# Column projections: 192 channels as 96 + 96 with a row of ones, or as 128 and a doubled 64 with the bias added on the way out

## The chip, the core and the metric

One Trainium2 chip, of which the kernel uses one core. The metric is the device time in microseconds of one execution; a median of three is given. Engines are named as in the profile: PE (TensorE matmul), PEld (its weight load), DVE (VectorE), ACT (ScalarE), POOL (GpSimd), SP (the queue that issues most transfers).

## What is computed

```python
x: (1, 32, 64, 192)                       # B, S, L, D; 12 heads of 16 channels
q, k, v = split(x @ w_row.T + b_row)      # row attention: scores summed over S, softmax over L
out = layer_norm(x + row_out, g1, beta1)
q, k, v = split(out @ w_col.T + b_col)    # column attention
col_attn = softmax(einsum('bilhc,bjlhc->bhijl', q, k), axis=-2)      # over the 32 rows, for each l
col_out = einsum('bhijl,bjlhd->bilhd', col_attn, v)
out = layer_norm(out + col_out, g2, beta2)
# then a spectral mixing (Hartley transforms over S, L and D, two small block-diagonal
# mixings, a soft threshold, the transforms back), added to out
```

The change lies in the column part, from the transposes behind the first layer norm to the transposes ahead of the second.

## The kernel before

All five engines run hand-written programs that meet at semaphores; each engine runs its program in order. The stages are: row attention, first layer norm, column attention, second layer norm, transforms and mixing. Tokens are 2,048, in 16 tiles of 128 or in NCH = 4 chunks of 512.

**Row stage.** The values are projected with 128 channels as one matmul and the other 64 as a second one (`row_values`, lines 719 and 724). The 64 lie in both halves of the partitions, so that two such narrow matmuls, one on either half, work for two tiles of tokens. Queries and keys (lines 752 and 762) are done in the same way, with weights of 32 columns.

**First layer norm.** ACT and DVE normalise `x_nat` (tokens on partitions) tile by tile; PE turns it (line 848, per unit of two tiles first channels 0 to 95 of both, then channels 96 to 191), and ACT (line 567) and DVE (line 1203) write it with gain and shift to `x1t`: partitions 0 to 95, two slots of 96 channels. Partition 96 of slot 0 holds ones (a POOL memset, line 395), so that the 97th row of the weights adds the bias.

**Column stage.** PE follows the list `SCHEDULE`, and ACT and DVE run through the same list with their own part of each step:

- `qk a`: three matmul groups of 128 output rows by 512 tokens. For chunk 0 in fp32 (line 877, two matmuls each, every fp32 matmul is two records of the trace). For chunks 1 to 3 in fp32r with operands split into a leading and a trailing part (line 869, six records each: low weights times high x, high times low, high times high, for both halves of 96). ACT makes the leading part (`leading_bits`), POOL the trailing one (line 461, `x1_lo`). ACT copies the results out to `k0`, `qk1`, `q0` (line 525); SP then scatters `k0` and half of `qk1` into `kx` by 12 transfers (line 370).
- `v a`: values of two token tiles, two matmuls each (line 887); ACT copies them to `vx` in four pieces.
- `s a`: the scores (line 910, weights of 32 columns); DVE takes the maximum and subtracts, ACT takes the exponential, DVE transposes.
- `pv a`: attention times values (line 925, weights of 32 columns); DVE divides.
- `pot a`: PE turns the result (line 897, two groups of 96 channels); for sums 0 to 4 ACT copies it out and POOL adds `x1t` (line 486), for sums 5, 6, 7 DVE adds `x1t` straight from PSUM (line 1215).

Three PSUM banks go round among `qk`, `v` and `pot` (`ring_free`).

**Second layer norm and after.** PE turns the sums back (`transpose_sums`, line 932: 16 tiles by two halves of 96), DVE takes statistics, POOL the inverse root, ACT normalises to `z2`; PE runs the first transform over `z2` (line 953, 64 records) behind the transposes in its own program; ACT and DVE write that out, and the next transform (line 971) follows.

Of the kernel before, what the change touches and what calls it, by code (L numbers as in the profile page):

```python
# [26 lines left out]
CH = C // 2  # L27
# [19 lines left out]
COL_G1, COL_B1, COL_G2, COL_B2, COL_MB1, COL_MB20, COL_MB21, COLS = 0, 2, 4, 6, 8, 12, 16, 18  # L47
# [45 lines left out]
def build(nc, d, out):  # L93

    ctx = ExitStack()
    with ctx:
# [16 lines left out]
        w_qk = sb("w_qk", [CH + 1, 2, 2 * C])  # L113
# [3 lines left out]
        w_v = sb("w_v", [CH + 1, 2, C])  # L117
# [39 lines left out]
        w_hi, w_lo, x_split = cs["hi"][0:CH + 1], cs["lo"][0:CH + 1], cs["x"][0:CH + 1]  # L157
# [60 lines left out]
        def side(j, odd):  # L218
# [8 lines left out]
        LOADS = ["w_row_v", "w_row_qk", "row_bias", "row_v_bias", "parity", "ident", "w_qk", "w_v", "cols", "ln2_gb", "mix1_in", "mix2_in", "mix2t_in",  # L227
# [4 lines left out]
        x_biased, x1_ones, attn_zero, kx_zero, vx_zero = (  # L232
            sem(n) for n in ("x_biased", "x1_ones", "attn_zero", "kx_zero", "vx_zero"))
# [12 lines left out]
        cq_mm, cq_act, cv_mm, cv_act = sem("cq_mm"), sem("cq_act"), sem("cv_mm"), sem("cv_act")  # L246
        ld_kx = [sem(f"ld_kx{a}") for a in range(NCH)]
# [24 lines left out]
        def x1_bank(q, ct):  # L272
# [20 lines left out]
                 "ident": ident, "w_qk": w_qk, "w_v": w_v, "cols": cols, "ln2_gb": ln2_gb, "mix1_in": mix1_in, "mix2_in": mix2_in, "mix2t_in": mix2t_in,  # L293
# [25 lines left out]
        def sum_parts(n):  # L319


            a, ct = divmod(n, 2)
            y2 = cl["y2t"][0:CH, ct, :].rearrange("p (s a b l) -> p a s b l", s=S, a=NCH, b=4)[:, a]
            turned = pb[ring_bank["pot", n]][0:CH, :].rearrange("p (l b s) -> p s b l", l=4, b=4)
            xv = x1t[0:CH, ct, a * TOK:(a + 1) * TOK].rearrange("p (b l s) -> p s b l", b=4, l=4)
            return y2, turned, xv

        @block.sync
        def _(sp):
# [4 lines left out]

            def load_with_bias(name):


                t = EXACT[name]
                sp.dma_start(t[0:CH, :, :], d[name][0:CH]).then_inc(ld[name], 16)
                sp.dma_start(t[CH:CH + 1, :, :], d[name][CH:CH + 1]).then_inc(ld[name], 16)  # L340
# [13 lines left out]
            load_with_bias("w_qk")  # L354
            load_with_bias("w_v")
            for name in LOADS[8:]:
                load(name)

# [22 lines left out]
        def _(pool):  # L381
# [13 lines left out]
            pool.memset(x1t[CH:CH + 1, 0, :], 1.0).then_inc(x1_ones, 1)  # L395
            pool.wait_ge(x1_ones, 1)
# [40 lines left out]
            pool.wait_ge(ld["w_qk"], 32)  # L437
# [18 lines left out]
            for a in range(1, NCH):  # L456
                n = slice(a * TOK, (a + 1) * TOK)
                pool.wait_ge(x1_hi, a)
                for ct in range(2):
                    k = slice(0, CH + 1 - ct)  # L460
                    o = pool.tensor_tensor(x_split[k, 1, ct, :], x1t[k, ct, n], x_split[k, 0, ct, :], ALU.subtract)  # L461
                    if ct == 0:
                        link(o)
                o.then_inc(x1_lo, 1)
                pool.wait_ge(x1_lo, a)
                if a == 1:
# [15 lines left out]
            for n in range(2 * NCH):  # L482
                if n not in SUMS_ON_DVE:
                    y2, _, xv = sum_parts(n)
# [34 lines left out]
        def _(act):  # L519
# [44 lines left out]
            def x1_out(q, ct):  # L564

                act.wait_ge(x1_mm, 2 * q + ct + 1)
                act.activation(x1t[0:CH, ct, :].rearrange("p (l s) -> p l s", s=S)[:, :, 8 * q:8 * q + 8],
                               x1_bank(q, ct)[0:CH, :].rearrange("p (s l) -> p l s", l=L), ACT.Identity,
                               bias=cols[0:CH, COL_B1 + ct:COL_B1 + ct + 1],
                               scale=cols[0:CH, COL_G1 + ct:COL_G1 + ct + 1]).then_inc(x1_act, 1)  # L570
# [6 lines left out]
            def leading_bits(a):  # L577

                n = slice(a * TOK, (a + 1) * TOK)
                for ct in range(2):  # L580
                    k = slice(0, CH + 1 - ct)
                    o = copy(x_split[k, 0, ct, :], x1t[k, ct, n])
                o.then_inc(x1_hi, 1)


            act.wait_ge(x1_ones, 1)
# [3 lines left out]
            for kind, a in SCHEDULE:  # L590
                if kind == "qk":
# [28 lines left out]
                if kind == "pot":  # L620
                    for n in (2 * a, 2 * a + 1):
                        if n not in SUMS_ON_DVE:
                            y2, turned, _ = sum_parts(n)
                            act.wait_ge(pot_mm, n + 1)
                            copy(y2, turned).then_inc(y2_act, 1)
# [69 lines left out]
        def _(pe):  # L695
# [144 lines left out]
            for u, tiles in enumerate(LN):  # L840
# [13 lines left out]
            pe.wait_ge(x1_ones, 1)  # L854
            pe.wait_ge(ld["w_qk"], 32)
# [580 lines left out]
```

## Time and profile before

| | us |
|---|---|
| median of three runs (161.82 to 164.23) | 163.68 |
| the profiled execution | 163.36 |
| its span, first to last instruction | 161.6 |
| PE busy | 144.1 (89%) |
| column stage on PE, line 877 to line 897 | 58.6 to 111.2 |

The profiled execution took 1.76 us more than its span. Work is followed on PE, whose row in the page is full through the column stage. PE's records overlap, because matmuls are pipelined; the pace is read from the chain (how long so many records took), not from the mean length of one.

### The profile page before, as it was taken

The numbers are of one execution on the slowest core, as the hardware profiler recorded it, in microseconds if no ns is written. First come the engines' busy times: TensorE is split into PE (matmuls) and PEld (weight loads), VectorE is DVE, ScalarE is ACT, GpSimd is POOL, SyncE is SP. The second block draws the span as 40 slices with busy tenths as digits, with TensorE's granted clock in tenths as the row PEclk, the third lists the DMA queues.
The fourth block names the chain that finished last, engine by engine and source line by source line (L and its number), as shares of the span: only waits on it lengthen the run. The fifth ranks groups of instructions, "written<-read, shape, count | busy, mean of one in ns | idle before, by whom it ended". The sixth has DMA issues, their size and how long they took to land.

```text
span 161.6 us, 3841 instructions
## 1 busy us (share of the span) xinstructions
PE 144.1 (89%) x1548; PEld 104.4 (65%) x1548; DVE 95.7 (59%) x251; ACT 76.6 (47%) x150; POOL 90.4 (56%) x84
## 2 busy tenths in 40 slices
PE   6699999999795689999999999965789999999792
PEld 2283224388792554877868788854688989578750
DVE  1000746246589860019398298989799926765783
ACT  3022331104319954495936849781199823543400
POOL 8999944888534879560150940019779999400000
PEclk9999999999999789999999999999999999999998
DMA  6899861000000001122121210000000000000047
GB/s 141 282 361 323 191 166 41 1 0 4 0 0 2 2 0 34 43 51 54 46 53 25 49 39 20 4 0 4 0 2 0 4 0 0 0 4 0 0 147 243
DMA packets 9519, 9.44 MB, mean 58 GB/s; under 512 B 2071, under 2 KB 7373, under 8 KB 9502
## 3 DMA queue, kind: packets, MB, share of 16 engines
q1 hardware_dynamic: 8814, 7.86, 17.6%
q10 hardware_dynamic: 688, 1.34, 2.9%
q8 instruction: 12, 0.20, 0.5%
q14 instruction: 5, 0.04, 0.1%
HBM read 6.05 MB, written 1.57 MB: 47 GB/s over the span
## 4 chain that ended last, share of the span: by engine, by line
PE 67%; DVE 11%; ACT 8%; DMA 5%; POOL 4%; issue 2%; SPq 1%; POOLq 0%; DVEq 0%
PE bank L869 7%; PE bank L752 7%; PE bank L910 5%; PE bank L719 5%; PE bank L887 4%; PE bank L971 4%; PE bank L762 4%; DMA arena<-x_t_dram 3%; PE bank L782 3%; PE bank L877 3%; PE bank L1081 3%; PE bank L724 3%; PE bank L1001 3%; PE bank L1031 2%; PE bank L989 2%; POOL arena L486 2%
## 5 line engine op out<-in xcount | busy, mean ns | idle before, releaser
L525 ACT ACTIVATE vx<-bank 32x384 f32<-32x384 f32 (+4 forms) x43 | 20.2, 478 | 11.9 <-PE bank L719 10.1
L1123 DVE TENSOR_SCALAR arena<-bank,row_bias,parity 128x512 f32<-128x512 f32 x12 | 9.2, 805 | 22.8 <-PE bank L762 17.5
L1223 DVE TENSOR_REDUCE w_row_v<-bank 128x12 f32<-128x384 f32 x16 | 8.8, 549 | 17.0 <-PE bank L910 17.0
L486 POOL TENSOR_TENSOR arena<-arena,x1t 96x512 f32<-96x512 f32 x5 | 7.7, 1549 | 14.0 <-ACT arena L525 13.7
L461 POOL TENSOR_TENSOR act_split<-x1t,act_split 97x512 fp32r<-97x512 f32 (+1 forms) x6 | 7.6, 1272 | 11.3 <-ACT act_split L525 11.1
L869 PE MATMUL bank<-act_split,table_split 97*128 97x512 f32 (+1 forms) x54 | 13.7, 407 | 0.0
L525 ACT ACTIVATE arena<-bank 128x512 f32<-128x512 f32 (+1 forms) x17 | 9.6, 595 | 6.7 <-PE bank L869 2.8
L910 PE MATMUL bank<-kx,arena 128*32 128x256 f32 (+1 forms) x256 | 11.9, 328 | 0.5 <-DMA kx<-arena 0.3
L869 PEld LDWEIGHTS bank<-act_split,table_split 97*128 97x128 f32 (+1 forms) x54 | 10.1, 190 | 3.0 <-issue 0.9
L887 PE MATMUL bank<-w_v,x1t 97*128 97x192 f32 (+1 forms) x64 | 11.6, 330 | 0.0
L752 PE MATMUL bank<-arena,w_row_qk 128*32 128x512 f32 x96 | 11.1, 597 | 0.0
L618 ACT ACTIVATE arena<-arena 128x768 f32<-128x768 f32 x8 | 6.8, 847 | 8.7 <-DVE arena L1225 8.7
L887 PEld LDWEIGHTS bank<-w_v,x1t 97*128 97x128 f32 (+1 forms) x64 | 10.5, 189 | 0.4
L538 ACT ACTIVATE arena<-bank,row_bias 128x512 f32<-128x512 f32 x6 | 4.1, 687 | 13.7 <-PE bank L762 8.3
L910 PEld LDWEIGHTS bank<-kx,arena 128*32 128x32 f32 x256 | 7.4, 110 | 4.8 <-DVE arena L1225 1.2
L393 POOL MEMSET kx<- 128x12288 f32 x1 | 10.3, 10342 | 0.1
L631 ACT ACTIVATE arena<-bank,shift,rstd 128x192 f32<-128x192 f32 x16 | 6.9, 508 | 6.1 <-DVE shift L1113 6.0
L445 POOL TENSOR_TENSOR rstd<-var_eps,power 128x2 f32<-128x2 f32 x8 | 5.6, 694 | 7.2 <-DVE var_eps L1110 6.9
L1225 DVE TENSOR_TENSOR arena<-bank,w_row_v 128x384 f32<-128x384 f32 x16 | 8.9, 557 | 0.6
L848 PE MATMUL bank<-ident,x_nat 128*96 128x128 f32 x32 | 6.2, 349 | 3.2 <-ACT x_nat L561 3.2
L719 PE MATMUL bank<-w_row_v,arena 128*128 128x192 f32 x32 | 7.8, 382 | 1.3 <-DMA arena<-x_t_dram 1.3
L953 PE MATMUL bank<-w_fwd,arena 128*112 128x102 f32 x64 | 7.3, 268 | 1.6 <-ACT arena L631 1.5
(129 smaller groups left out, 327.5 us busy)
## 6 DMA issues: line engine op xcount, KB each, us to landing
x_nat<-x_nat_dram SPq DMA_DIRECT2D x4, 384.0 KB, 8.1
kx<-arena SPq DMA_DIRECT2D x48, 32.0 KB, 1.9
out_dram<-arena SPq DMA_DIRECT2D x8, 192.0 KB, 2.0
arena<-x_t_dram ACTq DMA_DIRECT2D x2, 512.0 KB, 7.4
arena<-x_t_dram SPq DMA_DIRECT2D x2, 512.0 KB, 8.6
w_row_qk<-w_row_qk_dram ACTq DMA_DIRECT2D x1, 288.0 KB, 7.6
w_qk<-w_qk_dram SPq DMA_DIRECT2D x1, 288.0 KB
mix_in<-mix_in_dram SPq DMA_DIRECT2D x1, 224.0 KB, 12.4
```

Of the source, the lines that this page charges most:

```text
L393: pool.memset(kx[:, :, :, :, :], 0.0).then_inc(kx_zero, 1)
L461: o = pool.tensor_tensor(x_split[k, 1, ct, :], x1t[k, ct, n], x_split[k, 0, ct, :], ALU.subtract)
L486: pool.tensor_tensor(y2, y2, xv, ALU.add).then_inc(y2_pool, 1)
L525: return act.activation(o, i, ACT.Copy)
L719: return pe.matmul(place(half), r["xt"][:, 0, t * 128:(t + 1) * 128], w_row_v[:, 0, :], start=wide_first, stop=not wide_first)
L752: mm = pe.matmul(banks[which][32 * g:32 * g + 32, :], w_row_qk[:, w0:w0 + 32], r["xt"][:, 0, g * TOK:(g + 1) * TOK], start=wide_first, sto ...
L869: mm = pe.matmul(pb[ring_bank["qk", 3 * a + j]][:, :], w[0:CH + 1 - ct, ct, w0:w0 + 128], x_split[0:CH + 1 - ct, i, ct, :], start=(k == 0) ...
L887: mm = pe.matmul(pb[ring_bank["v", a]][:, i * C:(i + 1) * C], x1t[0:kk, ct, t * 128:(t + 1) * 128], w_v[0:kk, ct, :], start=(ct == 0), sto ...
L910: mm = pe.matmul(pb[3 + t % 3][32 * l4:32 * l4 + 32, h0 * S:h1 * S], src[:, a % 2, l * S:(l + 1) * S], kx[:, a % 2, h0:h1, l, :], start=Tr ...
L1123: o = dve.tensor_scalar(r["k"][:, p, par, :], pb[(2 * p + 1) % 6][:, :], row_bias[:, PAIRS + p:PAIRS + p + 1], parity[:, par:par + 1], ALU ...
L1223: dve.tensor_reduce(cmax[:, t, :], sc, AX.X, ALU.max).then_inc(cmax_dve, 1)
L1225: dve.tensor_tensor(heads(cl["sc"][:, a % 2, t % 4, :]), sc, wide(t), ALU.subtract).then_inc(cs_sub, 1)
```

## The change

The 192 channels are laid out in slots of 128 and 64 (`SLOT`). The weights `w_qk` and `w_v` are loaded with the last 64 channels in both halves of the partitions. The bias rows and the row of ones are gone: the bias of queries and keys is added at ACT's eviction, that of the values at the eviction of `pot` (for the sums on DVE, POOL writes `x1t` plus bias ahead of time). SP copies the 64-channel slot of `x1t` into partitions 64 to 127 in four transfers ahead of those to `kx`; ACT's `leading_bits` waits for them. A chunk of `qk` in fp32r has five records for each of its three groups: the last one multiplies 64 channels of leading parts and the same 64 of trailing parts at once. The first chunk pairs two narrow matmuls on different halves. `SCHEDULE` and the order of the halves in `pv` and `pot` are adapted.

```diff
-        SCHEDULE = [("qk", 0), ("qk", 1), ("v", 0), ("v", 1), ("s", 0), ("qk", 2), ("v", 2), ("pv", 0), ("s", 1),
-                    ("qk", 3), ("pot", 0), ("v", 3), ("s", 2), ("pv", 1), ("v", 4), ("v", 5), ("v", 6), ("s", 3),
+        SCHEDULE = [("qk", 0), ("v", 0), ("qk", 1), ("v", 1), ("v", 2), ("s", 0), ("qk", 2), ("s", 1), ("v", 3),
+                    ("pv", 0), ("qk", 3), ("pot", 0), ("s", 2), ("v", 4), ("pv", 1), ("v", 5), ("v", 6), ("s", 3),
                     ("pv", 2), ("v", 7), ("pot", 1), ("pv", 3), ("pot", 2), ("pot", 3)]
...
+        SLOT = [slice(0, 128), slice(128, C)]
+        HALVES = (1, 0)
...
+            sp.wait_ge(x1_act, NCH + 1)
+            sp.wait_ge(x1_dve, NCH - 1)
+            for a in range(NCH):
+                n = slice(a * TOK, (a + 1) * TOK)
+                sp.dma_start(x1t[64:128, 1, n], x1t[0:64, 1, n]).then_inc(ld_twice[a], 16)
             sp.wait_ge(kx_zero, 1)
...
-            pool.memset(x1t[CH:CH + 1, 0, :], 1.0).then_inc(x1_ones, 1)
-            pool.wait_ge(x1_ones, 1)
...
+                link(pool.tensor_tensor(x_split[:, 1, 0, :], x1t[:, 0, n], x_split[:, 0, 0, :], ALU.subtract))
+                tail = x_split[64:128, 0, 1, :]
+                pool.tensor_tensor(tail, x1t[64:128, 1, n], tail, ALU.subtract).then_inc(x1_lo, 1)
                 pool.wait_ge(x1_lo, a)
+                if a == 2:
+                    for i, m in enumerate(SUMS_ON_DVE):
+                        y2, _, xv, bias = sum_parts(m)
+                        pool.tensor_scalar(y2, xv, bias, None, ALU.add).then_inc(x1_vb, 1)
+                        pool.wait_ge(x1_vb, i + 1)
...
+                copy(x_split[:, 0, 0, :], x1t[:, 0, n])
+                act.wait_ge(ld_twice[a], 16)
+                copy(x_split[:, 0, 1, :], x1t[:, 1, n]).then_inc(x1_hi, 1)
...
-                        copy(dst[:, a % 2, :], pb[ring_bank["qk", 3 * a + j]][:, :]).then_inc(cq_act, 1)
+                        act.activation(dst[:, a % 2, :], pb[ring_bank["qk", 3 * a + j]][:, :], ACT.Identity,
+                                       bias=one[:, ONE_QK + 2 - j:ONE_QK + 3 - j]).then_inc(cq_act, 1)
...
-                        mm = pe.transpose(x1_bank(u // 2, ct)[0:CH, (t % 4) * 128:(t % 4 + 1) * 128],
-                                          x_nat[:, t, ct * CH:(ct + 1) * CH], ident[:, :])
+                        n = SLOT[ct].stop - SLOT[ct].start
+                        mm = pe.transpose(x1_bank(u // 2, ct)[0:n, (t % 4) * 128:(t % 4 + 1) * 128],
+                                          x_nat[:, t, SLOT[ct]], ident[:, :])
...
+                        wide(0)
+                        pe.wait_ge(x1_dve, NCH - 1)
+                        narrow(0, 0)
+                        wide(1)
+                        wide(2)
+                        narrow(1, 0)
+                        pe.wait_ge(ld_twice[0], 16)
+                        narrow(2, 1)
...
-                            parts = [(w, i, ct) for w, i in ((w_lo, 0), (w_hi, 1), (w_hi, 0)) for ct in range(2)]
+                        parts = [(w_lo[:, 0, w], x_split[:, 0, 0, :]), (w_lo[0:64, 1, w], x_split[0:64, 0, 1, :]),
+                                 (w_hi[:, 0, w], x_split[:, 1, 0, :]), (w_hi[:, 0, w], x_split[:, 0, 0, :]),
+                                 (w_hi[:, 1, w], x_split[:, 0, 1, :])]
...
-                        for ct in range(2):
-                            kk = CH + 1 - ct
+                        for slot, rows in enumerate((128, 64)):
                             mm = pe.matmul(pb[ring_bank["v", a]][:, i * C:(i + 1) * C],
-                                           x1t[0:kk, ct, t * 128:(t + 1) * 128], w_v[0:kk, ct, :],
-                                           start=(ct == 0), stop=(ct == 1))
+                                           x1t[0:rows, slot, t * 128:(t + 1) * 128], w_v[0:rows, slot, :],
+                                           start=(slot == 0), stop=(slot == 1))
...
-                return pe.transpose(lpb[t // 2][:, o:o + CH], cl["y2t"][0:CH, ct, t * 128:(t + 1) * 128],
-                                    ident[0:CH, 0:CH])
+                return pe.transpose(lpb[t // 2][:, o:o + n], cl["y2t"][0:n, slot, t * 128:(t + 1) * 128],
+                                    ident[0:n, 0:n])
...
             for t in range(NT):
                 if t >= 4:
-                    transpose_sums(t, 0)
-                mm = transpose_sums(t, 1)
+                    transpose_sums(t, 1)
+                mm = transpose_sums(t, 0)
```

## Rows read from the trace of the kernel before

**Rows 1.** The page: busy time of each engine, and PE's granted clock in 40 slices.
```profile
PE 144.1 (89%) x1548; PEld 104.4 (65%) x1548; DVE 95.7 (59%) x251; ACT 76.6 (47%) x150; POOL 90.4 (56%) x84
...
PEclk9999999999999789999999999999999999999998
```

**Rows 2.** Chain that ended last, row stage: start us, us, what, records.
```profile
35.45 0.85 PE bank L719 x4
36.29 0.85 PE bank L724 x8
37.15 1.50 PE bank L719 x8
```

**Rows 3.** Timeline of PE, 36.82 to 37.08: start us, us, what.
```profile
37.07 0.43 PE L719 MATMUL bank<-w_row_v,arena 128*128 128x192 f32 x1
```

**Rows 4.** Line 719: instructions, ns min/median/max, first and last start.
```profile
L719 PE MATMUL bank<-w_row_v,arena x32: 326/327/687, 6.5 to 40.0; 128*128 128x192 f32 x32
```

**Rows 5.** The chain again, where the weights have 32 columns.
```profile
13.20 1.85 PE bank L752 x16
15.05 1.88 PE bank L762 x32
16.93 3.57 PE bank L752 x32
```

**Rows 6.** The chain in the column stage.
```profile
58.59 5.43 PE bank L877 x12
...
74.07 4.41 PE bank L869 x18
78.47 1.31 PE bank L887 x8
...
95.38 4.12 PE bank L887 x24
```

**Rows 7.** Timeline of PE, 58 to 116: idle before and releaser in brackets.
```profile
71.09 2.97 PE L910 MATMUL bank<-kx,arena 128*32 128x256 f32 x64 [0.25 <-DMA kx<-arena]
...
83.51 0.86 PE L910 MATMUL bank<-kx,arena 128*32 128x256 f32 x16 [0.22 <-DVE arena L1225]
...
113.14 2.86 PE L932 MATMUL bank<-ident,arena 96*128 96x96 f32 x32 [1.97 <-POOL arena L486]
```

**Rows 8.** Line 370, SP's transfers to kx: ns, and us from issue to landing.
```profile
L370 SPq DMA_DIRECT2D kx<-arena x48: 507/589/1843, 61.3 to 96.7; - x48
...
DMA to landing us min/median/max: 1.8/1.9/3.3
```

**Rows 9.** Timeline of POOL, 40 to 126.
```profile
80.28 2.64 POOL L461 TENSOR_TENSOR act_split<-x1t,act_split 97x512 fp32r<-97x512 f32 x2 [7.63 <-ACT act_split L525]
...
108.30 4.78 POOL L486 TENSOR_TENSOR arena<-arena,x1t 96x512 f32<-96x512 f32 x3 [13.66 <-ACT arena L525]
```

**Rows 10.** Timeline of ACT, 58 to 116.
```profile
59.11 1.15 ACT L525 ACTIVATE act_split<-x1t 97x512 fp32r<-97x512 f32 x2 [0.56 <-DVE x1t L1203]
60.62 0.60 ACT L525 ACTIVATE arena<-bank 128x512 f32<-128x512 f32 x1 [0.36 <-PE bank L877]
...
105.58 1.96 ACT L525 ACTIVATE vx<-bank 32x384 f32<-32x384 f32 x4
```

**Rows 11.** Groups of instructions: an ACT eviction with bias.
```profile
L538 ACT ACTIVATE arena<-bank,row_bias 128x512 f32<-128x512 f32 x6 | 4.1, 687 | 13.7 <-PE bank L762 8.3 <-PE bank L752 5.4
```

**Rows 12.** All engines by stretch: busy us and records each, granted clock third from last.
```profile
53.40:54.45 1.05, 0.64 (x4) 0.39 (x4) 1.02 (x9) 1.05 (x4) 0.77 (x2) 1.00 0.00 0
...
55.35:56.20 0.85, 0.85 (x5) 0.80 (x5) 0.81 (x4) 0.76 (x2) 0.77 (x2) 0.50 0.03 10
...
58.60:63.80 5.20, 5.20 (x13) 2.38 (x13) 0.42 (x1) 2.34 (x4) 4.47 (x4) 1.00 0.05 13
```

**Rows 13.** Timeline, 52 to 80: the transposes behind the first layer norm.
```profile
54.49 3.67 PE L848 MATMUL bank<-ident,x_nat 128*96 128x128 f32 x16 [0.23 <-ACT x_nat L561]
```

**Rows 14.** Timeline of PE, 113 to 127: the first transform.
```profile
117.52 7.38 PE L953 MATMUL bank<-w_fwd,arena 128*112 128x102 f32 x64 [1.51 <-ACT arena L631]
```

**Rows 15.** Line 953 by stretch: PE busy, records, PEld busy, records, granted clock.
```profile
122.20:123.20 1.00, 1.00 (x13) 1.00 (x12) 1.00 0.00 0
```

More of the change, by code:

```diff
@@ L246, in build @@
         cq_mm, cq_act, cv_mm, cv_act = sem("cq_mm"), sem("cq_act"), sem("cv_mm"), sem("cv_act")
+        x1_vb = sem("x1_vb")
+        ld_twice = [sem(f"ld_twice{a}") for a in range(NCH)]
         ld_kx = [sem(f"ld_kx{a}") for a in range(NCH)]
@@ L319, in sum_parts @@
         def sum_parts(n):
[L322 to L326, printed above, removed]
+            a, slot = n // 2, 1 - n % 2
+            rows = slice(0, SLOT[slot].stop - SLOT[slot].start)
+            y2 = cl["y2t"][rows, slot, :].rearrange("p (s a b l) -> p a s b l", s=S, a=NCH, b=4)[:, a]
+            turned = pb[ring_bank["pot", n]][rows, :].rearrange("p (l b s) -> p s b l", l=4, b=4)
+            xv = x1t[rows, slot, a * TOK:(a + 1) * TOK].rearrange("p (b l s) -> p s b l", b=4, l=4)
+            return y2, turned, xv, one[rows, ONE_V + slot:ONE_V + slot + 1]
         @block.sync
@@ L566, in x1_out @@
                 act.wait_ge(x1_mm, 2 * q + ct + 1)
[L567 to L570, printed above, removed]
+                rows = slice(0, SLOT[ct].stop - SLOT[ct].start)
+                act.activation(x1t[rows, ct, :].rearrange("p (l s) -> p l s", s=S)[:, :, 8 * q:8 * q + 8],
+                               x1_bank(q, ct)[rows, :].rearrange("p (s l) -> p l s", l=L), ACT.Identity,
+                               bias=one[rows, ONE_B + ct:ONE_B + ct + 1],
+                               scale=one[rows, ONE_G + ct:ONE_G + ct + 1]).then_inc(x1_act, 1)
             for step in ACT_LN1:
@@ L622, in _ @@
                         if n not in SUMS_ON_DVE:
-                            y2, turned, _ = sum_parts(n)
+                            y2, turned, _, bias = sum_parts(n)
                             act.wait_ge(pot_mm, n + 1)
-                            copy(y2, turned).then_inc(y2_act, 1)
+                            act.activation(y2, turned, ACT.Identity, bias=bias).then_inc(y2_act, 1)
             act.wait_ge(z2_zero, 1)
@@ L860, in _, with wide, narrow @@
                     n = slice(a * TOK, (a + 1) * TOK)
-                    if a >= 1:
-                        pe.wait_ge(x1_lo, a)
+                    if a == 0:
+                        def wide(j):
+                            w0 = 128 * (2 - j)
+                            pe.matmul(pb[ring_bank["qk", j]][:, :], w_qk[:, 0, w0:w0 + 128], x1t[:, 0, n],
+                                      start=True, stop=False)
+                        def narrow(j, half):
+                            w0, k = 128 * (2 - j), slice(64 * half, 64 * half + 64)
+                            pe.matmul(pb[ring_bank["qk", j]][:, :], w_qk[k, 1, w0:w0 + 128], x1t[k, 1, n],
+                                      start=False, stop=True).then_inc(cq_mm, 1)
+                        wide(0)
[6 more added lines that the diff above has]
+                        narrow(2, 1)
+                        continue
@@ L879, in _ @@
+                        for k, (weights, x) in enumerate(parts):
+                            mm = pe.matmul(pb[ring_bank["qk", 3 * a + j]][:, :], weights, x, start=(k == 0), stop=(k == 4))
                         mm.then_inc(cq_mm, 1)
@@ L1380, in layout @@
     qk = np.r_[0:128, 128:C, C + 128:2 * C, C:C + 128]
[L1381 to L1382 removed]
+    a["w_qk"] = fold(w_col[qk].T)
+    a["w_v"] = fold(w_col[2 * C:].T)
+    once = lambda v: fold(v[:, None])[:, :, 0]
+    a["one"] = np.concatenate([once(g1), once(beta1), b_col[qk].reshape(3, 128).T, once(b_col[2 * C:])], 1)
     halves = lambda v: v.reshape(2, CH).T
```

107 lines of the change are left out of this document (37 added, 70 removed).

## The prediction

> **What bounds the kernel now.** I read the page first. PE is busy for 89% of the span and PEld, ACT, DVE and POOL for 47 to 65%, and the granted clock is full but for one dip [rows 1]. A share is an average, so the chain that ended last came second: from 58.6 us to 107 us it is nearly all PE, line after line [rows 6]. The timeline of PE shows how little it waits there: 0.25 us for a transfer to `kx`, 0.22 us for DVE [rows 7]. So the column stage costs what PE's records cost, and an edit is worth what it takes from or adds to them, until another engine falls behind. After the stage comes a stretch in which PE waits for DVE, POOL and ACT, and PE work is hidden there until it grows past the cover.
>
> **A price that the change turns on.** The new layout has matmuls over 64 partitions among those over 128, and outputs of 64 columns among those of 128. The row stage shows what that alternation costs. There wide records (line 719, 128 rows) and narrow ones (line 724, 64 rows) alternate in stretches with the same weights of 128 columns and the same 192 moving columns as `v` will have. Eight wide records took 1.50 us and four took 0.85 [rows 2]. Four more records are therefore 0.65 us, 0.1625 each, and each stretch pays 0.85 - 4 x 0.1625 = 0.20 us for its own start and end. The eight narrow ones, two at a time on either half, are four steps: again 0.85 us and 0.20. The first record behind a change lasts 0.43 us [rows 3], the usual one 0.33 [rows 4]; that is 0.10 of the 0.20, paid at the start of a stretch even if it holds one record. The rest lies at its end. With weights of 32 columns the fixed part is 1.85 - (3.57 - 1.85) = 0.13 us [rows 5]. Without a change of shape nothing of the sort is paid: 24 records of `v` in 4.12 us are 0.172 each, fixed part included, and 18 of `qk` in 4.41 are 0.245, or 0.233 with 0.20 taken off once [rows 6]. So I take 0.20 us for each stretch of one shape.
>
> The Trainium skill (TensorEngine Tiling (Array Packing), Key Properties) says that changing the tiling mode, not just the tile, drains the engine. By a drain alone, the 0.10 us at the end of a stretch, the sum below would be that of the second rival; the trace's 0.20 gives the forecast.
>
> **The change part by part.**
>
> *Records saved.* Chunks 1 to 3 of `qk` go from 18 records to 15: 9 x 0.233 = 2.1 us. In chunk 0 two narrow matmuls run side by side, as in the row stage: 12 records in 5.43 us [rows 6] are 0.43 each with the fixed part off, so two steps fewer are 0.86 us. If the wait between the two keeps them apart, that is lost (kept for the range). Together -2.96 us.
>
> *Shapes alternating on PE's path, to the end of `v 7`.* A call of `v` is now wide, narrow, wide, narrow, with two records each: four stretches. Eight calls are 32; `v 1` continues the wide end of `qk 1` (-1), and of before's calls only `v 4` to `v 6` together and `v 7` began a stretch of their own (-2): 29 more. A chunk of `qk` is wide, narrow, wide, narrow, wide, narrow, wide: 7 stretches, 21 for three chunks, of which two existed: 19 more. `qk 0` adds 3. `pot 0` is turned in 64 and then 128 columns where it had 96 in the 128-wide shape all along: 2 more. The new order parts `pv 0` from `s 1` and `s 2` from `pv 1`: 2 more. That is 55 stretches, at 0.20 us 11.0 us. Against 2.96 saved and some 0.5 us of waits that the slower PE absorbs [rows 7]: +7.5 us. One `v` call as a check: 8 x 0.1625 + 4 x 0.20 = 2.1 us, where 1.31 stands [rows 6].
>
> *Transposes behind the first layer norm (line 848).* They become two of 128 and two of 64 columns per unit. The last 16 took 3.67 us without a gap worth naming [rows 13], in a stretch with the granted clock at 0.50, 0.85 us for four; it is 1.00 again by 58.6 [rows 12]. At full clock 16 would be some 1.75 us; seven more changes add 1.4, if 64 columns change the shape (no row for a transpose: between nothing and 0.20 each; I take 0.20, as for other matmuls). The 3.5 us of low clock do 1.75 of these 3.15 us, the remaining 1.4 run after it: end about 59.4 for 58.16. +1.2 us; 0 if nothing is paid, +2.8 if the low clock goes on.
>
> *The four transfers and the wait of ACT.* SP issues them ahead of those to `kx`, some 0.63 us apart, and the second lands about 2 us after its issue [rows 8] (128 KB instead of 32; 3.3 at most by those rows). ACT, having made the wide leading part, sits at `ld_twice[1]`; behind it stand the eviction of `k0`, and behind that SP's 12 issues for `kx`. Counted from the start of `qk 0`: DVE done 0.4, second issue 1.0, landed 3.1, leading part 3.8, `k0` out 4.4 where it was 2.6; then 12 issues, 7.7, and landing 2.0: `s 0` may start at 14.2. POOL's trailing part, 2.6 us [rows 9], is ready at 6.6. PE needs for `qk 0` 5.1, `v 0` 2.1, `qk 1` 4.9, `v 1` 1.9, `v 2` 2.1: it comes to `qk 1` at 7.2 and to `s 0` at 16.1. Both waits are covered by PE's slower records, at no cost, and would bind if these were cheap.
>
> *Evictions with bias.* 0.69 us [rows 11] where a copy took 0.60 [rows 10]: +0.09 each, under PE's time; on the path lies one `pot` eviction, under 0.1. POOL's three new sums, nearest row 1.6 us each [rows 9], fit the 7.6 us that POOL waited ahead of its last chunk [rows 9]. The memset of ones and the larger weight loads lie before the first layer norm, behind work that ends later: nothing.
>
> *Tail of the stage.* `pv 3` waits for ACT's copy of `v 7`, as before [rows 10], so it moves with `v 7`; POOL's last three sums and DVE's move along.
>
> *Second layer norm.* Its 32 transposes took 2.86 us [rows 7] and were done at 116.0, 1.5 us ahead of the transform [rows 14]. Now the first eight are two stretches, and from tile 4 on narrow and wide alternate singly: 24 stretches. 2.7 + 26 x 0.20 = 7.9 us. Line 953 stands behind them on PE: 64 records at 0.10 [rows 15], 6.4 us. Its end, counted from the first transpose, goes from 117.52 + 7.38 - 113.14 = 11.8 to 14.3 us: +2.5. ACT's and DVE's evictions and line 971 follow at once. If a single record pays only 0.10, it is some +0.5.
>
> **Sum.** 1.2 + 7.5 + 2.5 = +11.2 us on the profiled execution's 163.36: 174.6, rounded 174.5. That execution lies 0.3 us under the median of 163.68, which changes nothing.
>
> **The rivals.**
>
> *The change of shape costs nothing here* (not slower). For it: the row stage's narrow matmuls use both halves, most of the new ones only the first. Against it: every change of shape there pays, wide to narrow and back. Then 2.96 us are saved, but PE reaches `s 0` at 12.7 and waits for `kx` until 14.2, and 0.9 us for POOL ahead of `qk 1`. `s 0` starts 1.7 us later than before, with 1.3 us of `v 2` done; 1.4 us come from `qk 2` and `qk 3`: about 162.3. It decides below 2.96 / 55 = 0.054 us per stretch.
>
> *Only the end of a stretch is paid, 0.10 us*, because the next weights are loaded while the last matmul runs. For it: inside a stretch weights are loaded like that. Against it: the 0.43 us of the first record [rows 3]. 55 x 0.10 - 2.96 - 0.5 = +2.0, half of the transposes' 1.2, and 0.5 at the second layer norm: 166.5.
>
> The Trainium skill (TensorE: Matmul & The Clock Gate, Part 2, on loading weights) states that the engine pulls a weight load ahead of matmuls in flight when it goes to the background buffer or to other rows. By that rule this rival holds; rows 3 speak against it across a change of shape.
>
> *More than the sum*: the low clock goes on, or `qk 0`'s pair does not run side by side. +1.6 and +0.9: 177.
>
> *Faster by over 2%*: all 2.96 us without any wait would be 160.4, just there.
>
> **How the numbers follow.** The forecast 0.62, the 0.10 price 0.16, more than the sum 0.08, nothing paid 0.11, faster 0.03. The range runs from the second rival to the third, 166.5 to 177.5, and leaves out the two last and little else; the forecast's own range is 171 to 176. About 2% is what a measurement of this kernel can tell from no change: 166.9 upward is slower. That holds the forecast, the third rival and nearly half of the second: slower 0.78, same 0.19, faster 0.03.
>
> **What would show it.** In the chain and the timeline of PE: a `v` call of 8 records near 2.1 us (1.4 would kill the price), a chunk of `qk` of 15 records near 4.9 (3.7 if free, 4.2 by the drain alone), `qk 0` near 5.1, `s 0` without a wait for `kx`, the 32 records of `transpose_sums` in about 7.9 us instead of 2.86, and line 953 without a gap behind its transposes. I am wrong if PE idles ahead of `s 0` or `qk 1`, or if the first record behind a narrow one lasts 0.33 us.

## The result and the profile after

The changed kernel takes 174.75 us (median of four, 173.28 to 174.97), where the kernel before took 163.41 beside it: 1.0709 times as long, interval 1.0654 to 1.0764. Here and below a time is the median of all executions of a version, while a ratio to the kernel before and its interval leave out executions that took over 1.5% more than the fastest of their version. The profiled execution took 174.74 us with a span of 173.0.

The page, busy time of PE and its granted clock in 40 slices, as in [rows 1]:

```profile
PE 158.1 (91%) x1539; PEld 104.0 (60%) x1539; DVE 95.4 (55%) x251; ACT 78.7 (46%) x150; POOL 94.5 (55%) x86
...
PEclk9999999999997899999999999999656999999999
```

PE executes nine records fewer and is busy 14.0 us longer. The clock dip behind the first layer norm is there as before; a second one has come, some 3/4 down the span.

The chain that ended last, in the column stage (start us, us, what, records), as in [rows 6]:

```profile
58.30 1.12 PE bank L868 x2
59.42 1.05 PE bank L873 x2
...
62.39 1.06 PE bank L873 x4
63.45 2.08 PE bank L901 x8
65.53 4.88 PE bank L893 x15
70.41 3.97 PE bank L901 x16
...
93.62 0.87 PE bank L911 x8
```

A call of `v` (now line 901) takes 2.08 us where 1.31 stood, a chunk of `qk` (line 893) 4.88 with 15 records where 18 took 4.41. The four narrow records of `qk 0` (line 873 at 62.39) take no longer than two: they run side by side. Turning `pot` (line 911) costs 0.87 us.

The timeline of PE, as in [rows 7, 13, 14] (start us, us, what, idle before in brackets):

```profile
54.16 3.56 PE L852 MATMUL bank<-ident,x_nat 128*128 128x128 f32 x16 [0.22 <-ACT x_nat L564]
...
74.31 3.06 PE L925 MATMUL bank<-kx,arena 128*32 128x256 f32 x64
...
119.35 8.42 PE L947 MATMUL bank<-ident,arena 64*128 64x64 f32 x32 [1.92 <-POOL arena L489]
127.56 8.80 PE L968 MATMUL bank<-w_fwd,arena 128*112 128x102 f32 x64
```

PE comes to the scores of chunk 0 (line 925) without a wait. The transposes behind the first layer norm (line 852) take what they took. The 32 transposes of the sums (line 947) take 8.42 us where 2.86 stood, and the first transform (line 968) follows them without a gap.

PE in slices of time through the second layer norm (from:to, us, busy, records, granted clock, DMA):

```profile
119.30:122.30 3.00, 2.95 (x17) 1.00 0.00 0
122.30:124.30 2.00, 2.00 (x7) 0.50 0.00 0
...
131.50:133.50 2.00, 2.00 (x17) 0.74 0.00 0
133.50:136.40 2.90, 2.87 (x31) 1.00 0.00 0
```

The clock is at 2.4 GHz (1.00) when the transposes begin, falls to 1.2 GHz (0.50) in their midst, and returns some 5 us into the transform.

So the 11.4 us between the two profiled executions (174.74 - 163.36) lie in three places. `qk 0` starts at 58.30 instead of 58.59: -0.3. From there to the first transpose of the sums it is 61.05 us instead of 54.55: +6.5. From that transpose to the end of the first transform it is 127.56 + 8.80 - 119.35 = 17.0 us instead of 11.8: +5.2. Below, the second length is called the column stage and the third the second layer norm. They are compared rather than totals, because `qk 0` starts anywhere from 56.9 to 58.8 us in these traces.

### The profile page after: what moved, and what is told of

Same layout as the page of the kernel before. It is cut to its first block, busy times and chain, and to the rows that moved or that the text cites. A ratio compares the mean times of both kernels' runs of the same rounds, so it can differ in the third digit from the quotient of the medians.

```text
span 173.0 us, 3832 instructions
## 1 busy us (share of the span) xinstructions
PE 158.1 (91%) x1539; PEld 104.0 (60%) x1539; DVE 95.4 (55%) x251; ACT 78.7 (46%) x150; POOL 94.5 (55%) x86
## 4 chain that ended last, share of the span: by engine, by line
PE 82%; ACT 5%; DVE 4%; DMA 3%; POOL 3%; issue 1%; POOLq 0%; DVEq 0%; ACTq 0%
PE bank L901 10%; PE bank L893 8%; PE bank L925 7%; PE bank L755 6%; PE bank L968 5%; PE bank L947 5%; PE bank L722 4%; PE bank L986 3%; PE bank L765 3%; PE bank L785 3%; DMA arena<-x_t_dram 3%; PE bank L1096 3%; PE bank L940 3%; PE bank L727 2%; PE bank L1016 2%; PE bank L1046 2%
## 5 line engine op out<-in xcount | busy, mean ns | idle before, releaser
L901 PE MATMUL bank<-w_v,x1t 128*128 128x192 f32 (+1 forms) x64 | 17.0, 375 | 0.0
L489 POOL TENSOR_TENSOR arena<-arena,x1t 64x512 f32<-64x512 f32 (+1 forms) x5 | 7.6, 1521 | 15.5 <-ACT arena L628 15.1
L893 PE MATMUL bank<-act_split,table_split 128*128 128x512 f32 (+1 forms) x45 | 14.8, 443 | 0.0
L901 PEld LDWEIGHTS bank<-w_v,x1t 128*128 128x128 f32 (+1 forms) x64 | 9.5, 186 | 7.3 <-issue 6.2
L893 PEld LDWEIGHTS bank<-act_split,table_split 128*128 128x128 f32 (+1 forms) x45 | 7.7, 187 | 6.3 <-issue 5.5
L947 PE MATMUL bank<-ident,arena 64*128 64x64 f32 (+1 forms) x32 | 8.4, 348 | 1.9 <-POOL arena L489 1.9
L599 ACT ACTIVATE arena<-bank,one 128x512 f32<-128x512 f32 x12 | 8.0, 684 | 4.6 <-PE bank L893 4.1
L852 PE MATMUL bank<-ident,x_nat 128*128 128x128 f32 (+1 forms) x32 | 6.2, 349 | 3.2 <-ACT x_nat L564 3.2
L968 PEld LDWEIGHTS bank<-w_fwd,arena 128*112 128x112 f32 x64 | 8.9, 234 | 0.0
L968 PE MATMUL bank<-w_fwd,arena 128*112 128x102 f32 x64 | 8.8, 316 | 0.0
```

Source lines behind the costliest of these rows:

```text
L599: act.activation(dst[:, a % 2, :], pb[ring_bank["qk", 3 * a + j]][:, :], ACT.Identity, bias=one[:, ONE_QK + 2 - j:ONE_QK + 3 - j]).then_in ...
L893: mm = pe.matmul(pb[ring_bank["qk", 3 * a + j]][:, :], weights, x, start=(k == 0), stop=(k == 4))
L901: mm = pe.matmul(pb[ring_bank["v", a]][:, i * C:(i + 1) * C], x1t[0:rows, slot, t * 128:(t + 1) * 128], w_v[0:rows, slot, :], start=(slot ...
L947: return pe.transpose(lpb[t // 2][:, o:o + n], cl["y2t"][0:n, slot, t * 128:(t + 1) * 128], ident[0:n, 0:n])
L968: mm = pe.matmul(lpb[2 * u + ct][0:CG, j * 6 * KW:(j + 1) * 6 * KW], z2[:, 4 * u + j, 2 * ct:2 * ct + 2, :].rearrange("p q c -> p (q c)")[ ...
```

## Experiments

The theory: each stretch of one row count on PE costs 0.20 us, and in the second layer norm the alternation also brings the clock down. The rivals: only the drain of 0.10 us is paid; the price belongs to the narrow records themselves; the clock falls whatever the shapes.

**v over 128 rows.** The lower half of `w_v` is filled with zeros, so that the second matmul uses all rows.

```diff
+                    pe.wait_ge(ld_twice[a // 2], 16)
...
-                        for slot, rows in enumerate((128, 64)):
+                        for slot in range(2):
...
-                                           x1t[0:rows, slot, t * 128:(t + 1) * 128], w_v[0:rows, slot, :],
+                                           x1t[:, slot, t * 128:(t + 1) * 128], w_v[:, slot, :],
...
-    a["w_v"] = fold(w_col[2 * C:].T)
+    wv = w_col[2 * C:].T
+    a["w_v"] = np.stack([wv[0:128], np.concatenate([wv[128:C], np.zeros((64, C), f)])], 1)
```

> The changed kernel with the second matmul of v over all 128 rows: the doubled channels meet rows of zeros in the lower half of the weights (loaded as zeros, so the sum is the same), and the call waits for the doubling transfer of its chunk. Theory: no change of shape is left in a v call, 8 records take 1.3 to 1.5 us, the eight calls some 5.3 us less, 169.4 us; PE may come to s 0 early enough to wait a few tenths for kx. Rival (the v calls are slow because of the order of the steps, or of PSUM): 174.75, no change.

171.62 us, 1.0537 times before (1.0487 to 1.0587). From its chain, then from its timeline of PE:

```profile
83.71 1.50 PE bank L902 x8
```

```profile
114.91 9.83 PE L948 MATMUL bank<-ident,arena 64*128 64x64 f32 x32 [1.91 <-POOL arena L489]
124.53 8.61 PE L969 MATMUL bank<-w_fwd,arena 128*112 128x102 f32 x64
```

A call takes 1.50 us, 0.58 less: three stretches at 0.19. The column stage (58.27 to 114.91) falls by 4.4, nearly the 4.6 of eight calls. The second layer norm takes 1.2 us more, 18.2 instead of 17.0, with the clock at 0.50 for about 13.6 us instead of 10.2. Of the 2.2 us by which the total missed the expectation, this is about half; most of the other half is that the expectation put the saving of the eight calls at 5.3 us.

**v in another order.** The same four records, as wide, narrow, narrow, wide.

```diff
-                        for slot, rows in enumerate((128, 64)):
+                        for k, slot in enumerate((i, 1 - i)):
+                            rows = (128, 64)[slot]
...
-                                           start=(slot == 0), stop=(slot == 1))
+                                           start=(k == 0), stop=(k == 1))
```

> The v call issues the same four records (two over 128 rows, two over 64), but as wide, narrow, narrow, wide, so that a call has two shape changes where it had four. Theory (0.20 us for each stretch of one shape): a call falls by 0.40 us, 2.08 to 1.68, eight calls by 3.2, to about 171.5. Rival (the price belongs to each record over 64 rows, whatever stands beside it): sixteen narrow records as now, 174.7.

172.28 us (171.43 to 176.86), 1.0531 (1.0442 to 1.0621). From its chain:

```profile
83.17 1.89 PE bank L902 x8
...
98.71 3.58 PE bank L902 x16
```

The expectation miscounted. A call that stands between other shapes keeps its first stretch: wide, two narrow, wide are three, not two. By the price that is 8 x 0.1625 + 3 x 0.20 = 1.90 us, and 1.89 came. Two calls in a row have five stretches, 16 x 0.1625 + 5 x 0.20 = 3.60, and 3.58 came. Four, three and one stretch (2.08, 1.89, 1.50) lie on one line of 0.19 to 0.20 us each, and the narrow records are as many at four as at three: the price belongs to the stretch, not to the record.

**The low-weight record over 128 rows**, and then **over 128 rows with 64 columns of weights.**

```diff
-                        parts = [(w_lo[:, 0, w], x_split[:, 0, 0, :]), (w_lo[0:64, 1, w], x_split[0:64, 0, 1, :]),
+                        parts = [(w_lo[:, 0, w], x_split[:, 0, 0, :]), (w_lo[:, 1, w], x_split[:, 0, 1, :]),
```

```diff
-                        parts = [(w_lo[:, 0, w], x_split[:, 0, 0, :]), (w_lo[0:64, 1, w], x_split[0:64, 0, 1, :]),
+                        parts = [(w_lo[:, 0, w], x_split[:, 0, 0, :]), (w_lo[:, 1, w.start:w.start + 64], x_split[:, 0, 1, :]),
...
-                            mm = pe.matmul(pb[ring_bank["qk", 3 * a + j]][:, :], weights, x, start=(k == 0), stop=(k == 4))
+                            mm = pe.matmul(pb[ring_bank["qk", 3 * a + j]][0:64 if k == 1 else 128, :], weights, x, start=(k == 0), stop=(k == 4))
```

> The changed kernel with the one narrow record of each group of qk 1 to 3 (low weights times the leading part of the last 64 channels) taken over all 128 rows, which adds the product of the low parts. 15 records a chunk as before, none over 64 rows. Theory: a chunk takes 15 x 0.233 = 3.5 to 3.7 us for 4.85, three chunks 3.6 us less, 171.1 us. If a single record paid only the end of its stretch, a chunk would save 0.6 and the kernel 1.8: 172.9.

> The low-weight record of the shorter slot goes over all 128 rows, but with 64 columns of weights in place of 128: half of that small product is left out. Theory (a change of the column count costs nothing, in matmuls as in transposes): a qk chunk takes 3.7 us, as with all 128 rows and 128 columns, and the run about 172.0. Rival (transposes alone are exempt, and any change of shape costs 0.20 a stretch): the chunk stays at 4.85 and the run at about 174.7.

With 128 columns 172.0 us, 1.0554 (1.0511 to 1.0597); with 64 columns 171.53, 1.052 (1.0436 to 1.0605). Chunk 3 in the chain, first with 128 columns, then with 64:

```profile
87.80 3.64 PE bank L893 x15
```

```profile
87.38 3.66 PE bank L893 x15
```

The changed kernel's chunk 3 took 4.83 us. Taking the row change away takes 1.2 us from a chunk: six stretches at 0.20. Putting 64 columns in the place of 128 puts nothing back. The prediction had no row for this. The gain of 3.6 us did not all arrive; the timeline of the version with 128 columns shows where it went:

```profile
74.06 3.05 PE L925 MATMUL bank<-kx,arena 128*32 128x256 f32 x64 [0.49 <-DMA kx<-arena]
...
81.17 2.98 PE L925 MATMUL bank<-kx,arena 128*32 128x256 f32 x64 [0.45 <-ACT arena L599]
```

The scores of chunks 0 and 1 now wait for the transfers to `kx` and for ACT's eviction. The column stage (58.71 to 117.51) is 2.25 us shorter, not 3.6: these waits are 0.94 us of the difference, and 0.34 more lies between `pot 1` and the transposes of the sums.

**Sums in groups of four.** From tile 4 on, four narrow transposes, then four wide ones.

```diff
-            for t in range(NT):
-                if t >= 4:
-                    transpose_sums(t, 1)
-                mm = transpose_sums(t, 0)
-                if t % 2:
-                    mm.then_inc(y2_mm, 1)
+            for t4 in range(0, NT, 4):
+                for t in range(t4, t4 + 4):
+                    if t4:
+                        transpose_sums(t, 1)
+                for t in range(t4, t4 + 4):
+                    mm = transpose_sums(t, 0)
+                    if t % 2:
+                        mm.then_inc(y2_mm, 1)
```

> The changed kernel with transpose_sums in groups of four tiles: four narrow, four wide, and so on: 8 stretches for 26. Theory, two parts. The transposes: 32 records at 0.083 us and 8 x 0.20 make 4.3 us for 8.42. The granted clock: it fell to 0.50 for 10 us in the middle of the alternating transposes and is laid to that alternation, so it should hold at 1.00, and line 968 should take 6.5 to 7.4 us for 8.8. Together the end of line 968 comes at about 12.3 us behind the first transpose for 17.0: 4.7 us less, 170.0 us. Rival on the clock (it fell because PE had idled 1.9 us ahead of the transposes): it falls here too, and only some 2 us are gained, 172.7.

172.0 us (170.07 to 173.01), 1.0487 (1.042 to 1.0553). The timeline of PE, in the slowest execution, of 173.01 us:

```profile
119.88 6.67 PE L947 MATMUL bank<-ident,arena 64*128 64x64 f32 x32 [1.91 <-POOL arena L489]
126.34 8.28 PE L970 MATMUL bank<-w_fwd,arena 128*112 128x102 f32 x64
```

1.75 us less for the transposes and 2.3 less for the second layer norm (14.7), though the clock stood at 0.50 from nearly the first transpose on in this execution. So the clock can fall with 8 stretches as with 26. How often it does isn't shown: the mean granted clock of the four executions was 0.960 to 0.975, highest in the one of 170.07 us, which has no trace.

**Sums over 128 rows.** Every transpose over 128 rows and to 128 columns; what is too much is overwritten or not read.

```diff
-                return pe.transpose(lpb[t // 2][:, o:o + n], cl["y2t"][0:n, slot, t * 128:(t + 1) * 128],
-                                    ident[0:n, 0:n])
+                return pe.transpose(lpb[t // 2][:, o:o + 128], cl["y2t"][:, slot, t * 128:(t + 1) * 128], ident[:, :])
```

> Every transpose of the sums over 128 rows and with 128 columns of output; the upper half of the second slot's rows is not a sum, and what it gives is overwritten or not read. Theory (the alternation of row shapes makes the 0.46 us pairs, and the granted clock falls because of that pace): the 32 transposes go at the 0.165 us that four x1 transposes show (0.66 us), 5.3 in place of 8.42, the clock stays at 1.00, the second layer norm's transposes and first transform together take about 12 us in place of 17.0, and the run about 169.7. Rival (the clock falls in this stage whatever the shapes): 32 transposes at the 0.22 us that sixteen took at half clock (3.56) make 7.1, the transform stays at 8.8, about 173.2.

170.5 us, 1.0451 (1.037 to 1.0532). Timeline of PE, and PE in one slice of time:

```profile
118.46 3.71 PE L947 MATMUL bank<-ident,arena 128*128 128x128 f32 x32 [1.90 <-POOL arena L489]
123.03 7.39 PE L967 MATMUL bank<-w_fwd,arena 128*112 128x102 f32 x64 [0.85 <-ACT arena L634]
```

```profile
119.00:121.00 2.00, 2.00 (x21) 1.00 0.00 0
```

3.71 us for 32, 0.116 each, at full clock throughout in this execution; the second layer norm is 11.96 us, within 0.2 of before, and PE waits for ACT ahead of the transform again, as in [rows 14]. Larger records all of one shape take fewer microseconds than the alternating ones. The mean granted clock of the four executions went from 0.966 to 0.987 (0.951 to 0.961 in the changed kernel, 0.965 to 0.987 in the kernel before beside them); the median lies 1.6 us above the profiled execution of 168.86, so the low clock need not be gone from each of them.

**Sums all over 64 rows.** The same, but small: of the wide half 64 channels are left out.

```diff
-                return pe.transpose(lpb[t // 2][:, o:o + n], cl["y2t"][0:n, slot, t * 128:(t + 1) * 128],
-                                    ident[0:n, 0:n])
+                return pe.transpose(lpb[t // 2][:, o:o + 64], cl["y2t"][0:64, slot, t * 128:(t + 1) * 128],
+                                    ident[0:64, 0:64])
```

> The changed kernel with every transpose of the sums over 64 rows: of the wide half the upper 64 channels are left out (old values stand in their place). So each record is as small as the small ones, but no shape changes between them. Theory (the shape changes slow the records down and bring the clock with them): 32 transposes at no more than the 0.116 us that records over 128 rows take (3.71 us for 32), clock 1.00 throughout, about 12 us from the first transpose to the end of the first transform, run about 169.7. Rival (records over half the rows bring the clock down by themselves, whatever stands between them): the clock falls to 0.50 for some 10 us again, the stage takes 15 us or more, run about 172.7 or more.

170.25 us, 1.0447 (1.0365 to 1.0529). Timeline of PE, and PE in slices of time:

```profile
118.09 3.46 PE L947 MATMUL bank<-ident,arena 64*128 64x64 f32 x32 [1.92 <-POOL arena L489]
122.46 9.45 PE L968 MATMUL bank<-w_fwd,arena 128*112 128x102 f32 x64 [0.91 <-ACT arena L634]
```

```profile
119.00:121.00 2.00, 2.00 (x21) 0.50 0.00 0
...
125.00:127.00 2.00, 2.00 (x12) 0.50 0.00 0
```

Both sides were half right. Without changes of shape the 32 records take 3.46 us, most of them at half clock: the rest of the 8.42 came with the changes. But the clock fell without them, about 0.35 us into the transposes, and stayed low until 6 us into the transform. That the fall takes the alternation is refuted. (Here too PE had been idle for 1.9 us ahead of the transposes. The version over 128 rows had the same 1.9 us and kept its clock, so that idle time alone doesn't bring the fall; with other records it may have a part.) The second layer norm took 13.8 us, between the two expectations.

**The kernel before with one part of the change: the first half of the sums over 64 rows.**

```diff
-                return pe.transpose(lpb[t // 2][:, o:o + CH], cl["y2t"][0:CH, ct, t * 128:(t + 1) * 128],
-                                    ident[0:CH, 0:CH])
+                n = 64 if ct == 0 else CH
+                return pe.transpose(lpb[t // 2][:, o:o + n], cl["y2t"][0:n, ct, t * 128:(t + 1) * 128],
+                                    ident[0:n, 0:n])
```

> The kernel before, with the transposes of the sums' first half over 64 of its 96 rows, so that 64 rows alternate with 96; 32 channels of the second layer norm are left out (old values stand in their place). Nothing else is changed. Theory (the alternation alone makes the slow pairs and the fall of the granted clock): the stage from the first transpose to the end of the first transform goes from 11.8 to about 17 us, as in the changed kernel, and the run from 163.7 to about 168.8. Rival (the alternation costs its 0.20 a stretch and the clock stays at 1.00): about 14.3 us and 166.2. Rival (the fall has another cause in the changed kernel): 163.7.

167.23 us, 1.026 (1.0199 to 1.0321). Timeline of PE, and PE in slices of time:

```profile
113.07 7.64 PE L933 MATMUL bank<-ident,arena 64*128 64x64 f32 x32 [1.95 <-POOL arena L486]
120.50 9.25 PE L954 MATMUL bank<-w_fwd,arena 128*112 128x102 f32 x64
```

```profile
113.00:119.00 6.00, 5.93 (x28) 0.76 0.01 1
119.00:125.20 6.20, 6.20 (x32) 0.50 0.00 0
```

One half of these transposes made smaller, and nothing else, makes the second layer norm 16.7 us instead of 11.8: +4.9, nearly all of the changed kernel's 5.2. All four executions had a mean clock of 0.959, where the kernel before beside them had 0.964 to 0.987.

**The kernel before with v's second matmul over 64 rows.**

```diff
-                                           x1t[0:kk, ct, t * 128:(t + 1) * 128], w_v[0:kk, ct, :],
+                                           x1t[0:64 if ct else kk, ct, t * 128:(t + 1) * 128], w_v[0:64 if ct else kk, ct, :],
```

> The kernel before, with v's second matmul over 64 of its 96 rows; 32 channels are left out of the product. Nothing else is changed. Theory (0.20 us for each stretch, and a call has four in place of one): a v call goes from about 1.5 to 2.1 us and a pair of calls by about 1.3, in all +4.9, of which some 0.5 is taken from waits that stand there now: about 168.0. Rival (the price belongs to something else in the changed call, its 128-row weights or its unequal halves): 163.7.

168.29, 170.35, 171.11 and 171.5 us beside 162.84. The shortest, with a mean clock of 0.969, lies at the expected 168.0; the profiled one is that of 170.35 us, with 0.949. From its chain, then PE in slices of time:

```profile
77.86 1.89 PE bank L887 x8
...
95.94 7.82 PE bank L887 x24
```

```profile
95.80:98.00 2.20, 2.20 (x19) 1.00 0.11 25
98.00:101.00 3.00, 3.00 (x12) 0.86 0.00 0
101.00:104.00 3.00, 3.00 (x10) 0.50 0.03 5
104.00:107.00 3.00, 3.00 (x40) 0.50 0.00 0
```

The price came in the kernel before too: 1.89 us where [rows 6] has 1.31, three stretches more. Three calls in a row are twelve stretches, 24 x 0.1625 + 12 x 0.20 = 6.3 us by the price; 7.82 came, with the clock at 0.50 from about 100.2 us on and through most of the scores that follow. PE had not waited since 83.5 us. In the changed kernel at most two calls of `v` stand together, and the clock held there.

The same trace shows the second layer norm with its transposes unchanged, 96 rows throughout, when the clock falls:

```profile
119.24 4.11 PE L932 MATMUL bank<-ident,arena 96*128 96x96 f32 x32 [1.95 <-POOL arena L486]
123.62 8.33 PE L953 MATMUL bank<-w_fwd,arena 128*112 128x102 f32 x64 [0.27 <-ACT arena L631]
```

```profile
122.00:124.00 2.00, 1.73 (x11) 0.50 0.00 0
```

The clock was at 0.50 from about 120.6 to 127.4 us, and the second layer norm took 12.7 us. So neither a change of rows nor a smaller transpose is needed for the fall. But a low clock behind transposes of one shape costs about 1 us here (12.7 for 11.8) and 2 us in the 64-row version (13.8), whereas alternating single transposes and a low clock together cost 4.2 to 6.4 (16.0 to 18.2 in the six traces that have both).

**All three over 128 rows** (v, the low-weight record, the sums), and then **ACT's order changed** as well: the first copy of `leading_bits(1)` stays where it was, the wait and the second one come behind the eviction of `k0`.

```diff
-                copy(x_split[:, 0, 0, :], x1t[:, 0, n])
+                if a > 1:
+                    copy(x_split[:, 0, 0, :], x1t[:, 0, n])
...
-            leading_bits(1)
+            copy(x_split[:, 0, 0, :], x1t[:, 0, TOK:2 * TOK])
...
                                       bias=one[:, ONE_QK + 2 - j:ONE_QK + 3 - j]).then_inc(cq_act, 1)
+                        if (a, j) == (0, 0):
+                            leading_bits(1)
```

> All three together: v's second matmul over 128 rows with zeros in the lower half of w_v, the low-weight record over 128 rows, every transpose of the sums over 128 rows. The only row changes left are those of qk 0. Theory: v -4.6, qk -3.6, given back some 1.5 in waits for the staged heads and for the split (0.16 and 0.49 in front of the first scores with one of the two alone), the second layer norm -5: about 163. Rival (the clock falls in the second layer norm all the same): about 166.5. Rival (the staging chain over the leading bits, POOL, qk 1 and the DMAs of the heads takes more than 3): about 165.

> The version with every row change but those of qk 0 taken out, and ScalarE's eviction of the first chunk's k moved ahead of its second leading copy, which waits for the doubling transfer. Theory (the first scores stand 1.38 us behind the heads' transfers, which stand behind that eviction): the eviction begins some 1.5 us sooner, the wait for the heads goes, and the run falls by about 1.4 from 164.3 to 162.9, under the kernel before at 163.7. Rival (the split, now behind three more instructions, makes qk 1 late by as much): 164.3. Rival (the end is set by the sums on POOL whatever comes before): 164.3 too, with a longer idle time ahead of the transposes of the sums.

All over 128 rows: 164.26 us, 1.0031 times before (0.9974 to 1.0088). From the chain between the doubling transfer and the first scores:

```profile
58.10 2.38 DMA x1t<-x1t
60.50 0.63 ACT act_split L528
61.12 0.59 ACT arena L599
...
69.34 2.16 DMA kx<-arena
...
71.63 0.38 PE bank L926
```

The chain that the slow records had covered now sets the start of the scores: ACT sits at the wait for the doubled half, and behind it stand the eviction of `k0`, SP's twelve issues and their landing. PE waits 1.38 us at 71.63 (timeline). With the eviction ahead of that wait: 162.43 us, 0.9973 times before (0.994 to 1.0006). Its timeline:

```profile
64.34 3.69 PE L896 MATMUL bank<-act_split,table_split 128*128 128x512 f32 x15 [0.42 <-POOL act_split L462]
...
70.56 3.06 PE L929 MATMUL bank<-kx,arena 128*32 128x256 f32 x64
...
77.79 2.98 PE L929 MATMUL bank<-kx,arena 128*32 128x256 f32 x64 [0.52 <-ACT arena L600]
...
110.80 3.71 PE L951 MATMUL bank<-ident,arena 128*128 128x128 f32 x32 [1.94 <-POOL arena L489]
```

The wait for `kx` is gone, and the column stage is 53.5 us (57.27 to 110.80) where it was 55.0 without the new order and 54.55 before. That version stands level with the kernel before: the interval reaches just past 1. It also overlaps that of the version without the new order, so what the order is worth is read from the column stage, 1.5 us, in one trace of each.

## Why the prediction was right, and where it missed

**The price was right, and the total came with it, in part by luck.** 174.5 was forecast, 174.75 came. The price of 0.20 us per stretch, taken from the row stage [rows 2], held in lines that had never alternated: `v` 2.08 (2.1 forecast), a chunk of `qk` 4.83 to 4.88 (4.9), `qk 0` 5.15 (5.1). The first narrow record in the call of `v` at 85.14 us lasted 0.43 us, as in [rows 3], and not the 0.33 that would have spoken against the price. The experiments on `v` show that it counts stretches. The rivals with nothing or half of it paid would have needed a `qk` chunk of 3.7 or 4.2 us.

**The column stage**, +7.5 forecast, came out at +6.5. Of the 55 stretches the two of `pot 0` pay nothing, since only the columns change there (0.87 us). That is 0.4. Another 0.2 lies behind `v 7`: from the start of `pot 1` to the transposes of the sums 7.76 us, where 7.96 stood. The remaining 0.4 would follow if each of the other 53 stretches cost 0.193, as in the version with v over 128 rows, and not 0.20; they weren't measured one by one.

**Wrong: the transposes behind the first layer norm.** For seven changes between 128 and 64 columns the prediction took 0.20 each, "as for other matmuls", and +1.2 us. They cost nothing: 3.56 us where 3.67 stood, and the qk version with 64 columns shows that an ordinary matmul doesn't pay for that change either. What the row stage had shown was a change of rows; reading it as one of any shape was the error.

**Wrong: the size of the second layer norm**, +2.5 forecast, +5.2 measured. The term took the transposes at full clock (7.9 us, 8.42 came) and the transform at 6.4 us behind them (8.80 came). The clock fell to 0.50 in their midst. The prediction had low clock as a rival in the first layer norm only, and put it at nothing here. The kernel before with nothing changed but those transposes repeats it with +4.9. The part that was priced, the changes of shape, is the larger one: with them gone a low clock alone made it 12.7 and 13.8 us. Why the clock fell stays open.

**So the sum was as close as it was by luck**: the misses, -1.5 at the first layer norm, -1.0 in the column stage and +2.7 in the second layer norm, cancel. The first is read from the start of `qk 0`, which moves by almost 2 us between traces; that line 852 takes no longer than line 848 did is the firm part of it.

**The covered waits** were where the prediction put them: no wait at the scores of chunk 0 as long as PE's records were slow, and one of 1.38 us, with 0.27 for POOL ahead of `qk 1`, as soon as they were cheap. The rival in which nothing is paid, 162.3 us, had given `s 0` such a wait; the version with 128 rows everywhere shows it.

**The drain and the clock.** A change of rows cost 0.20 us a stretch here, and a change to 64 columns over the same rows nothing (3.66 and 3.64 us). The Trainium skill (TensorEngine Tiling (Array Packing), Key Properties) says that a change of the tiling mode drains the engine. The trace agrees that something is paid, at the changes of rows.

The clock fell in the alternating transposes, in the 64-row ones and in one trace of the 96-row ones, and came back under the transform, but it stood at 1.00 through 32 transposes over 128 rows. The Trainium skill (TensorE: Matmul & The Clock Gate, Part 4: PE-mode transpose) says that the full clock doesn't engage for transposes. The trace agrees in part.

## What to carry to other kernels

Before a layout mixes 128 and 64 partitions on TensorE, count the stretches of equal rows in program order and price them by a place in the trace where such rows alternate; a half filled with zeros can be cheaper than a half left out, and nine records saved don't pay for some fifty changes. Where a run of transposes or of short alternating records grows, look at the granted clock there and price what stands behind it at half clock as well. When the expensive records are gone, the chains they covered come up (here ACT's wait ahead of an eviction), and the order has to follow.

## What the runs showed of the hardware that was not expected

- A change from 128 to 64 rows is paid for, one from 128 to 64 columns is not: 64 rows among 128 cost 0.20 us a stretch, 64 columns among 128 over the same rows 0.02 us in a chunk of three such records. A change from 32 to 128 columns seems to be paid: behind the scores, whose weights have 32 columns, a `v` call over 128 rows takes 8 x 0.1625 + 0.20 = 1.50 us, and behind a chunk of `qk` one of the kernel before takes 1.31.
- For transposes one shape matters more than a small shape: 32 over 128 rows take 3.71 us and 32 over 96 rows 2.86, both at full clock; 32 over 96 or 64 rows mostly at half clock take 4.11 and 3.46; 64 and 128 in turn take 8.42.
- PE can lose its clock while it is busy: 16.7 us after its last wait in a run of twelve `v` stretches, and amid transposes of the sums, which begin behind 1.9 us of idle time in nearly all of these traces. When it fell varied, from almost at once to 5.4 us into the transposes, and the executions of one version (sums over 128 rows) had means from 0.966 to 0.987. What brings it down stays open: it fell with alternating rows, with 64 rows alone and once with the unchanged 96 rows, which kept the full clock in the trace of the kernel before. The traces with 128 rows show only that it can stay up.
